# 32 unread TensorE products between the first normalisation and the first expert unit, and a new order of the work

**Profiler page.** One profiled execution on the slowest core, in us unless ns is written; L12 is line 12 of the kernel. 1 busy time (PEld: TensorE's weight loads), 2 busy tenths in 40 slices (PEclk: granted clock), 3 DMA queues, 4 the chain that ended last, 5 costly groups with the idle time before them and its releaser, 6 DMA issues.

```text
span 496.4 us, 8530 instructions; the slowest of 8 cores (486.0 to 496.4 us)
## 1 busy us (share of the span) xinstructions
PE 431.8 (87%) x1987; PEld 339.4 (68%) x1987; DVE 351.5 (71%) x881; ACT 317.9 (64%) x645; POOL 188.1 (38%) x188
## 2 busy tenths in 40 slices
PE   2756989999999987789779978999999998699897
PEld 2445757676778866687648747788888876466685
DVE  2876889888668755666845653788896886678674
ACT  1444767776677565667657635568775675388884
POOL 2433355555323311300430431257375565332543
PEclk9965899999999997789977985999999999599999
DMA  7930310021100180000110000522144110020601
GB/s 209 337 125 2 87 42 24 0 63 47 43 2 0 36 297 9 0 2 2 40 46 1 1 2 0 188 61 75 49 146 148 65 45 1 1 65 3 170 23 42
DMA packets 10833, 31.01 MB, mean 62 GB/s; under 512 B 1249, under 2 KB 1377, under 8 KB 9122
## 3 DMA queue, kind: packets, MB, share of 16 engines
q1 hardware_dynamic: 10786, 30.47, 19.7%
HBM read 29.81 MB, written 0.66 MB: 61 GB/s over the span
## 4 chain that ended last, share of the span: by engine, by line
PE 60%; DVE 15%; issue 9%; ACT 7%; DMA 5%; POOL 2%; DVEq 1%; SPq 0%; ACTq 0%; POOLq 0%
PE group_psum L922 7%; PE group_psum L1149 7%; PE group_psum L1150 6%; PE group_psum L1151 6%; PE group_psum L924 6%; PE group_psum L923 6%; PE group_psum L1376 3%; DVE group_work L1076 3%; PE group_psum L1396 2%; PE group_psum L550 2%; DMA x_all<-in_x 2%; PE group_psum L1382 2%; PE group_psum L704 1%; PE group_psum L1751 1%; PE group_psum L1830 1%
## 5 line engine op out<-in xcount | busy, mean ns | idle before, releaser
L1106 POOL TENSOR_TENSOR group_hid_low<-group_work,group_hid_high 128x512 fp32r<-128x512 f32 x88 | 120.5, 1375 | 197.8 <-ACT group_hid_high L1089 197.5
L1089 ACT ACTIVATE group_hid_high<-group_work 128x512 fp32r<-128x512 f32 x176 | 106.3, 626 | 28.5 <-DVE group_work L1076 21.4
L1039 ACT ACTIVATE group_psum<-group_psum,constants 128x512 f32<-128x512 f32 x80 | 52.0, 654 | 31.2 <-PE group_psum L924 30.7
L922 PE MATMUL group_psum<-tokens_high,big_high 128*128 128x512 f32 x128 | 55.8, 436 | 3.8 <-DVE group_work L1073 1.9
L1149 PE MATMUL group_psum<-group_hid_high,big_high 128*128 128x512 f32 x128 | 52.4, 409 | 1.4 <-DVE group_hid_low L1104 1.0
L924 PE MATMUL group_psum<-tokens_high,big_low 128*128 128x512 f32 x128 | 51.8, 405 | 0.0
L923 PE MATMUL group_psum<-tokens_low,big_high 128*128 128x512 f32 x128 | 51.6, 403 | 0.0
L1150 PE MATMUL group_psum<-group_hid_low,big_high 128*128 128x512 f32 x128 | 50.4, 394 | 0.0
L1151 PE MATMUL group_psum<-group_hid_high,big_low 128*128 128x512 f32 x128 | 50.3, 393 | 0.0
L1104 DVE SCALAR_TENSOR_TENSOR group_hid_low<-group_work,group_hid_high 128x512 fp32r<-128x512 f32 x56 | 41.8, 751 | 1.1 <-ACT group_hid_high L1089 1.0
L1076 DVE TENSOR_TENSOR group_work<-group_psum,small_high 128x512 f32<-128x512 f32 x40 | 27.5, 688 | 16.6 <-ACT group_psum L1039 8.3
(11 more groups left out here) (289 smaller groups left out, 1003.8 us busy)
## 6 DMA issues: line engine op xcount, KB each, us to landing
big_raw<-in_experts SPq DMA_DIRECT2D x8, 1024.0 KB, 12.0
small_raw<-group_rows SPq DMA_DIRECT2D x27, 256.0 KB, 3.5
small_high<-group_rows SPq DMA_DIRECT2D x27, 256.0 KB, 3.3
mid_raw<-in_lstm SPq DMA_DIRECT2D x2, 1024.0 KB, 21.9
mid_raw<-in_experts SPq DMA_DIRECT2D x2, 1024.0 KB, 6.1
small_raw<-in_experts SPq DMA_DIRECT2D x1, 1024.0 KB, 4.9
constants<-in_constants SPq DMA_DIRECT2D x1, 972.5 KB, 7.7
x_all<-in_x SPq DMA_DIRECT2D x2, 256.0 KB, 5.6
```

The costliest lines, as they stand in the source:

```text
L922: pe.matmul(bank, w.high[:, mix.first(k)], high_x, start=True, stop=False)
L1039: act.activation(mix.raw_hidden(k), mix.product(k), mix.layer.act, bias=mix.bias(k)).then_inc(mix.hid_ready, 1)
L1089: act.activation(mix.halves(k)[0], mix.hidden(k), ACT.Relu if mix.rectified[k] else ACT.Copy).then_inc(mix.high_ready, 1)
L1106: return engine.tensor_tensor(low, mix.hidden(k), high.bitcast(F32), ALU.subtract)
```

**Old kernel.**

- time, median of 3 runs: 497.5 us (lowest 496.42)
- profiled execution, its own time: 497.92 us
- its span on the slowest core (core 3): 496.4 us
- spans of the eight cores: 486.0 to 496.4 us
- mean granted TensorE clock of the cores: 0.917 (core 3) to 0.946
- TensorE busy: 431.8 us (87%)
- VectorE, ScalarE, GpSimd busy: 71%, 64%, 38%
- chain that ended last: TensorE, VectorE, issue, ScalarE, DMA: 60%, 15%, 9%, 7%, 5%

**Reference program.**

```
x = x + attention(_layernorm(x), adj)          # layer 0, softmax over masked h @ h.T
x = x + experts(_layernorm(x))                 # 8 experts, hidden 512, relu, top 2
x = x + convolutions_and_lstm(_layernorm(x))   # layer 1, LSTM over windows of 1 to 4 nodes
x = x + experts(_layernorm(x))                 # 8 experts, hidden 128, gelu, top 2
x = x + edge_attention(_layernorm(x))          # layer 2, 256 edges, 4 heads
x = x + experts(_layernorm(x))                 # 16 experts, hidden 256, relu, top 2
x = x + hops(_layernorm(x))                    # layer 3
x = x + experts(_layernorm(x))                 # 8 experts, hidden 256, gelu, top 2

h = act(x @ w1[e] + b1[e]); y = h @ w2[e] + b2[e]; out = out + combine[..., e:e + 1] * y
```

**Modification.** A new stage Warm waits once, and then issues products of the identity with 512 columns, read from one column of it, into a bank that nothing reads at that time. Eight such stages are placed; only the first has products (32), the other seven are a wait each. The first stage's bank is the first one of group 1, and its last product stands ahead of group 1's attention in the order. The string TURNS, now with the two new rows, is another one throughout. Row letters shift by two: `=` and `>` are the new rows. In the new string the 33 first `=` (one wait and 32 products) stand between tick 1 of group 0's first norm and tick 2 of its second norm (`A` is group 0's first chain: 4 ticks of norm, 15 of attention, 4 of norm, 11 of routing).

```diff
@@ -209,6 +209,11 @@
     def needs(self, t):
 
         return []
+
+    def all_needs(self, t):
+        return self.needs(t) + (self.warmed if t == 0 else [])
+
+    warmed = []
 
 
     def pe(self, pe, t):
@@ -1993,30 +1998,52 @@
                 .then_inc(self.ready, 1)
 
 
+class Warm(Stage):
+
+
+    def __init__(self, chip, bank, free, last, before=()):
+        self.chip, self.bank, self.free, self.last, self.before = chip, bank, free, last, list(before)
+        self.ticks = 1 + PRODUCTS[count_of(chip, "warms", 1)]
+
+    def needs(self, t):
+        return self.before if t == 0 else []
+
+    def pe(self, pe, t):
+        chip = self.chip
+        if t == 0:
+            pe.wait_ge(*self.free)
+            return
+        pe.matmul(self.bank, chip.ident_r[:, :], chip.ident_r[:, 0:1].to_broadcast([P, COLS]), start=True, stop=True)
+
+
 def ticks_of(*stages):
 
     return [(stage, t) for stage in stages for t in range(stage.ticks)]
 
 
-LETTERS = "ABCDEFGHIJKLMNOPQRSTUVWXYZabcdefghijklmnopqrstuvwxyz0123456789!#$%&()*+,-./:;<=>?@[]^_`{|}~"
-
-
-TURNS = ("@@A]ABA]]]AA]AA_^^AA_ABA]_^AAB]A]A]A^AA^]A^A]ABA]A]A[A[APAAP_A^^AAA^N^ABQNA^PNOPB^QMPLNMBMKLKBLJPMJM"
...
+LETTERS = "ABCDEFGHIJKLMNOPQRSTUVWXYZabcdefghijklmnopqrstuvwxyz0123456789!#$%&()*+,-./:;<=>?@[]^_`{|}~'"
+
+
+PRODUCTS = (32, 0, 0, 0, 0, 0, 0, 0)
+
+
+TURNS = ("]]_AA{=_=A=AA{A==AAB==__`_A_`AA`B=A==A=_A==A=_A====BA==`==`_===A=A===A_=A=__=B=A`AA^`A^`AABAPA`A_NPA"
+         "A`{NA`BPNPANO`BMMLLPKBQMQLKPNMJBJMPL|KMPLBNLM`J|QKKPJJKQMQMPLLNP`KMKJL{LJMPKNKJPJLBMLPJMKNLPM`MPBLJB"
...
 
 
 class Row:
@@ -2036,7 +2063,7 @@
     for letter in "".join(TURNS):
         row = rows[letter]
         stage, t = row.ticks[row.at]
-        before = stage.needs(t) + (row.after if row.at == 0 else [])
+        before = stage.all_needs(t) + (row.after if row.at == 0 else [])
         assert ended.issuperset(before), (row.name, t)
         order.append((stage, t))
         ended.add((stage, t))
@@ -2069,17 +2096,18 @@
         before = [[(x_loaded[0], 16)], [(x_loaded[1], 16)]]
         chains, parts = [], []
         ends = [(setup, 0), (setup, 0)]
-        mixtures, routings, lstms = [], [], []
+        mixtures, routings, lstms, attentions = [], [], [], []
         for layer in LAYERS:
             for g, side in enumerate(chip.sides):
                 norm = Norm(side, g, before[g])
                 if layer.n == 0:
                     stages = [Attention(side, norm)]
+                    attentions.append(stages[-1])
                 elif layer.n == 1:
                     stages = [Convolutions(side, norm)]
                     for p in range(1, SKIPS + 1):
                         stages.append(Lstm(side, g, p, lstm_split, stages[-1].done))
-                    lstms.append(stages[-1])
+                    lstms.append(stages[1:])
                     stages.append(AddHidden(side, g, stages[-1].done))
                 elif layer.n == 2:
                     stages = [Edges(side, norm, tables, routings[GROUPS - 1].done if g == 0 else None)]
@@ -2100,9 +2128,20 @@
                       [(mixture.scaled_ready, mixture.units + mixture.K) for mixture in (first, second)]),
                  Load(splits[2], ins["experts2"], [(mixture.down, mixture.K - 1) for mixture in (first, second)],
                       [(mixture.down_ready, mixture.units + mixture.K) for mixture in (first, second)]),
-                 Load(splits[3], ins["experts3"], [(lstm, lstm.ticks - 1) for lstm in lstms],
-                      [lstm.done for lstm in lstms])]
-        order = placed(chains + parts + [Row(f"load{n}", [load]) for n, load in enumerate(loads, 1)] + [
+                 Load(splits[3], ins["experts3"], [(steps[-1], steps[-1].ticks - 1) for steps in lstms],
+                      [steps[-1].done for steps in lstms])]
+        warms = [Warm(chip, chip.sides[1].psum[:, 0:COLS], (setup.identities, 1), attentions[1], [(setup, 1)]),
+                 Warm(chip, chip.down[1][:, :], mixtures[1].done, lstms[1][1], [(mixtures[1].tail, mixtures[1].tail.ticks - 1)])]
+        for g in range(GROUPS):
+            lstm = lstms[g][-1]
+            warms.append(Warm(chip, chip.down[g][:, :], lstm.done, mixtures[GROUPS + g].down, [(lstm, lstm.ticks - 1)]))
+        for n in range(1, 3):
+            for former, mixture in zip(mixtures[n * GROUPS:(n + 1) * GROUPS], mixtures[(n + 1) * GROUPS:]):
+                warms.append(Warm(chip, mixture.bank[:, :], former.done, mixture.down,
+                                  [(former.tail, former.tail.ticks - 1)]))
+        for warm in warms:
+            warm.last.warmed = [(warm, warm.ticks - 1)]
+        order = placed(chains + parts + [Row(f"warm{n}", warms[n::2]) for n in range(2)] + [Row(f"load{n}", [load]) for n, load in enumerate(loads, 1)] + [
             Row("setup", [setup]), Row("layer_one", [layer_one]),
             Row("tables", [tables], (setup, 1)),
             Row("split0", [splits[0]]),
@@ -2110,7 +2149,7 @@
             Row("split1", [lstm_split, splits[1]], [(first.up, 0), (tables, tables.ticks - 1)]),
             Row("hop_parts", [hop_parts], (tables, tables.ticks - 1)),
             Row("split2", [splits[2]], [(mixture.down, mixture.K - 1) for mixture in (first, second)]),
-            Row("split3", [splits[3]], [(lstm, lstm.ticks - 1) for lstm in lstms])])
+            Row("split3", [splits[3]], [(steps[-1], steps[-1].ticks - 1) for steps in lstms])])
         with nc.Block() as block:
             @block.sync
             def _(sp):
```

More of the change, by code:

```diff
@@ new lines @@
+LETTERS = "ABCDEFGHIJKLMNOPQRSTUVWXYZabcdefghijklmnopqrstuvwxyz0123456789!#$%&()*+,-./:;<=>?@[]^_`{|}~'"
+PRODUCTS = (32, 0, 0, 0, 0, 0, 0, 0)
+TURNS = ("]]_AA{=_=A=AA{A==AAB==__`_A_`AA`B=A==A=_A==A=_A====BA==`==`_===A=A===A_=A=__=B=A`AA^`A^`AABAPA`A_NPA"
+         "A`{NA`BPNPANO`BMMLLPKBQMQLKPNMJBJMPL|KMPLBNLM`J|QKKPJJKQMQMPLLNP`KMKJL{LJMPKNKJPJLBMLPJMKNLPM`MPBLJB"
+         "KLNP^MJKBPNJMPLKQ`KJ|^BMJMPBLNKP|LBQKJMLQBPBLMBJNMKJBPPKJLLKBNKJJMLKPMPBKBMJNLBPLJ`MMKL{PKNBJJBYKBLP"
+         "KMBBPMYLB|WJNWPM|LYBWKYBLPKYBJZZXJNWMKMLLYJVKJJKWVJVUTUVSUTIUIVYTVZITSYUCVUTTWSUSYVSCTYSVCUWUSYVTCVZ"
+         "YT{WCSYU|SUZCVTU|TYCSWSVCYVCTYU|VUWZCYSVYWTCUUSVTVCSYUCTUYCVTWSTVUCTUSTYCCCTVSYYW{USZCCVZVCUSCYTTCCU"
+         "SWYCCVVYSWSUTSCUVYTCCY{VCWSCU{YVUCUCTYTWSCVSCVTUTYCYSTUTCWVSSVCCCSUTSUTCSCCCRRRCD>CDCC?DCDCCDCDDCC|D"
+         "DC@@CCDDCCD||CDCDC~DCCD=CCDCDDDDCC~DCDCDDCDCDDCDDhCDCCCDDfhDCDDDfhCfDDCChfD|DDhgDhD|DeDgDedDfdDg@cD{"
+         "DeDcdgeDbDdDgcDfhbDDehDdcgDecbfDdgD~DeDbgcDfebdcD>bDbdcDbaDDaDaED=EDEEDDDDpDEEDEnpEDDEDEonpEnpmoEl~m"
+         "opkEmlnpo~mnEjopkEE~ljmEon~klmlEjnEkpkolEmknjljEkjom~ljEkEEjiEiEEEi>FEFEFFEFEE[FEEEE~FEEEFFxEEEFExFE"
+         "FvE~xvEFvw~yxFxuvtuxwFtysvrFsrututuyFsyuxuFrtsxFFvrtstrxuFsx@uFtFvFssxFturrrxFsF~ytu's~F'vtusxFy~yxF"
+         "tvrurFyutxxrs[r~FFFvuuxsttuFxstryFsxyFvyutFryrxsustFvxrsFutxrvFrFsr6Ftut4xuxt6Fv4uuF6xFtsrtFu64sx4s{"
+         "6t'5vs3y7rr77322u1x536420x1733sr3u71sr26y~036702xtvt102u437y66ux21}t4103~216t0360221s433r0v6x2161232"
+         "4rusut03x6rts12rv0su61tsr3r407sr032s61602131r7472610'13q2q3261006qq17q436234q0103q21664203072q636341"
+         "0q2670132G604G3=2210376G112G362041326G01107G64033211G0'0G{2G100'z'GGGzzGzzzzGGGzGz>GHGHHG(GHG(HHGG'G"
+         "HHH&H%%((%H%$()(H#%)$H)&)%#H$!!$$9H#$9((#H!H%!$%#H##H)9'H9(!$H;9%/H#!!;/9$(H;H(!%9H;#:9$/./#!-.%;,<-"
+         "$(;<:./.)+/<%(.,.-$#+;,9!%(;$-/.-,++</!-,;%,.+/);-$#./.(<,%9;-/+-$!-,<;.(/++#-.#-;<9!%/,;/+.9,!.9-;#"
+         ",+-$,/;,++,+.!9/.#9+--!,,9+8+88***",)
```

**Forecast.** Where the products go in, a chain of small steps bounds the kernel, not TensorE. Delay of 0.5 us less 1.5 and 2.1 us from the clock sums to -3.1 us: 494.4 us, range 487 to 501.

**Outcome.** Faster: a run takes 2.4% less time than it did.

The changed kernel takes 484.88 us (median of 4 runs, 484.31 to 485.25) against 496.96 us of the kernel before in the same comparison (median of 4). The ratio is 0.976, with a 95% interval of 0.974 to 0.979: 2.4% faster. Ratios and intervals here leave out executions in the chip's slower state (one of the four before, at 535.68 us; the other three have a median of 496.42 us) and the medians don't, so a ratio can differ a little from the quotient of two medians.

A forecast was written before the change was run, and what follows sets the result against it.

The forecast's parts named there:

- the last term of the sum: Whole kernel: the new order and seven waits without products, priced at zero, with some 5 us of spread either way.
- The forecast's reason for a lead to survive: After 60 us: TensorE is nearly always busy, so a lead won earlier should survive; no size given.
- -1.5 us for the attention's batches: Group 0's attention: at the full clock its last product batch (2.06 us) and the probabilities' turning (1.1 us) lose half.
- -2.1 us for half of what lies behind: Routing transposes, gate products, weight transposes and early expert products: a clock that holds gives 4.2 us, half of it counted.
- +0.5 us for delay: Group 0's first chain: perhaps 0.5 us of the 32 products' TensorE time delays real work.
- The cost of the products: Before the routing's transposes: 32 products cost 7.4 to 13.4 us of TensorE time, nearly all in its idle gaps.
- The opposite side: Later layers: seven waits and new order open TensorE gaps of about 1 us each, clock falls as before: 504 us.

**Why the prediction was wrong.**

The forecast was 494.4 us in a range of 487 to 501, within 2% at 0.81; the measured time is 484.88 us. The main cause of the gain is the new order of the whole program, not the 32 products: with the products left out and the new order kept the kernel takes 484.35 us, 2.6% under the kernel before, and with the products put alone into the old order it takes 497.7 us, a ratio to the kernel before of 0.9985 (0.994 to 1.003).

**The step that failed** is the last term of the sum, which put the reordering of the whole program at nothing: "I price that at zero, with some 5 us of spread either way". It is worth 12 us in the median core, in three stretches, of which the first two come to some 9 us and the third to 3:

- *Before 53 us, 4.2 us.* The largest piece is the routing of group 0. TensorE waited 3.31 us for VectorE ahead of the transposes of the routing weights, and 0.23 us in the new order. Two VectorE operations on this path, of 128x8 and 128x64 elements, took 1.09 and 1.00 us beside two GpSimd operations, and take 0.17 and 0.23 us in the new order, where GpSimd starts only behind them. Moving one GpSimd chunk of the weights' split in the old order, and with it the GpSimd operation queued behind it, gave them 0.17 and 0.23 us too and 1.6 us of lead; but the lead was down to 0.3 us some 13 us later, behind another stretched VectorE operation, and the kernel took 495.51 us against 497.65 us, a ratio of 0.997 (0.994 to 1.001). Another 0.69 us was a VectorE split placed between the steps of the routing; in the new order it stands behind them. The clock comes back sooner also without products: 15.4 us at the low level before 55 us instead of 18.8 us in the median core; why was not taken apart.
- *From 53 to 121 us, 5.0 us.* The first mixtures. With the new order in this stretch alone the kernel takes 493.12 us against 497.65 us, a ratio of 0.989 (0.984 to 0.995). TensorE waited in many pieces, most of 0.2 to 0.6 us and one of 1.7 us on three of the cores, for VectorE's biasing, scaling and splitting. The median core has 12 such gaps in the kernel before and 3 in the new order, and its idle time falls from 5.0 to 2.5 us. Each gap costs some 0.24 us more than its idle time: the first product behind it takes 0.47 us instead of 0.40, and the last one ahead of it is waited out for its 0.40 us, where in a row the next starts after 0.23. From 85 us to 115 us these waits are gone, at a full clock on both sides. Which of the many moved ticks does how much was not taken apart.
- *From 188 to 207 us, 3 us.* The LSTM of layer 1. With the new order up to 115 us and the old one behind it the kernel takes 487.34 us, and this part of the lead is missing. Between 160 and 230 us the new order without products has 5.1 us at the low clock, the kernel before 8.5 us and the one with the old order here 10.2 us. In the stretch itself, in the median core, idle time falls by 1.1 us and the time at the low level by 3.4 us (from 5.1 to 1.7), which at half speed is worth 1.7 us at most. Whether the clock stays up because the gaps are shorter, and which moved ticks do it, was not tested: the order of this part makes the 3 us, and the way it does so is open.

The first two could be read in the profile before. A 128x8 operation of 1.10 us stood in the chain of waits, six times as long as the 0.17 us of the subtraction on 128x8 elements in the same routing:

```profile
42.02 0.17 DVE L780 TENSOR_TENSOR group_shifted<-group_top 128x8 f32<-128x8 f32 x1
...
44.44 1.09 DVE L798 TENSOR_TENSOR group_pair<-group_pair,group_inverse 128x8 f32<-128x8 f32 x1
```

And TensorE's waits on the slowest core from 53 to 121 us come to 4.9 us. The forecast used neither. That a reordered program is worth its own term, priced by the waits it can remove, was the missed step. The order doesn't avoid collisions: summed over the program, VectorE operations run some 26 us over their undisturbed length (the shortest tenth of each line and shape in the kernel before) with the new order and some 23 us before, in the median core. It puts more of them where TensorE doesn't wait. The forecast's reason for a lead to survive, that TensorE is nearly always busy after 60 us, held for most of the new order's lead but not for the 1.6 us of the one moved chunk, which went in a wait at 62 us.

The Trainium skill, "SBUF — State Buffer", section "SBUF: two separate sides", says that VectorE, when it reads two SBUF inputs against a GpSimd operation that reads SBUF, and GpSimd share a port pair that is "an **exclusive lock**, not a bandwidth split", and that the later one waits. The trace agrees: both stretched operations have two SBUF inputs and end within 0.08 us of the GpSimd operation beside them.

**The products, predicted -1.5 us for the attention's batches, -2.1 us for half of what lies behind, +0.5 us for delay.** The first was right in size on the slowest core: the last attention batch fell from 2.06 to 1.13 us and the four transposes that turn the probabilities from 1.09 to 0.63 us. On other cores there was less to win, as five of the eight had 0.63 us for these transposes before already. The changed kernel leads its twin without products by 1.2 us in the median core from 50 us to the end; that is one execution of each, and two executions with the same start differ by 0.4 us in one case and 1.3 us in another at 50 us, so the size of this lead is not firm. The products also halved two batches that the forecast left out: the eight at 17.80 us fell from 2.05 to 1.13 us and the four at 19.64 us from 1.06 to 0.60 us, on nearly every core alike. The second term, for what lies behind, gave nothing: the last product ends at 33.6 us, TensorE then waits 2.08 us, the window from 36 to 42 us has clock 0.50 as before, and its batches take 1.60 and 1.85 us as before. Nor does the 1.2 us show in the time, which is the slowest core's: 484.88 us with products, 484.35 us without, with ratios to the kernel before of 0.976 (0.974 to 0.979) and 0.974 (0.967 to 0.982). In the old order no lead is left at 53 us: that kernel is 0.4 us behind, in an execution whose TensorE began 0.8 us later, and the 3.3 us wait for VectorE is still there. What the products delay, put at 0.5 us, was not measured by itself.

The Trainium skill, "TensorE: Matmul & The Clock Gate", section "What's actually happening", has the clock set by how busy the engine has been of late. The trace agrees in this: 8.5 us at the low level before 55 us with the products, 15.4 us without, in the same order.

**The cost of the products** was estimated at 7.4 to 13.4 us of TensorE time in idle gaps. That held: the unread products took 10.2 us in the median core, and the idle time before the first expert product is 14.7 us with them and 19.0 us without, in the same order.

**The opposite side**, 504 us through seven further waits and new gaps, didn't come: the kernel without products has the same seven waits and takes 484.35 us.

**What to carry to other kernels.**

When a diff carries a new order beside its named change, price the two apart, and run them apart first: here two runs settled it. Read the longest small operations in the chain of waits: one far above another of its shape may be held up by a neighbour, and the engine to look at is then one that isn't in the chain. A lead won by removing one wait can go in the next stage, as the 1.6 us did here; compare the traces at equal progress and see at which stage it goes.

**What was not expected of the hardware.**

- A VectorE operation on 128x8 elements took 1.09 us instead of 0.17 us beside a GpSimd operation on 128x512, in all eight cores of the kernel before alike. It ended when the GpSimd operation did, so the price was the rest of that operation and not a share of the small one.
- 32 unread products halved the time at the low clock before 55 us (15.4 to 8.5 us) and moved the time of the kernel by nothing that can be measured (484.35 to 484.88 us).
- The granted clock reads 0.98 from 30 to 36 us of the kernel after, and 0.50 in the next window, where TensorE is busier (5.22 us against 3.92): a record of full clock ahead of a gap doesn't say that the work behind it gets it.
- The granted clock reads 1.00 up to 24 us in the kernel before (core 3) and in the kernel after (core 2), and yet the same batches take nearly twice as long in the first:

```profile
17.80 2.05 PE L588 MATMUL group_psum<-group_work 128*128 128x128 f32 x8 [1.03 <-ACT group_work L609]
19.64 1.06 PE L550 MATMUL group_psum<-constants,group_work 128*128 128x128 f32 x4
...
18.99 1.13 PE L593 MATMUL group_psum<-group_work 128*128 128x128 f32 x8 [0.18 <-ACT group_work L614]
19.96 0.60 PE L555 MATMUL group_psum<-constants,group_work 128*128 128x128 f32 x4
```

The first clock record of a core lies at 21.2 to 24.3 us in the kernel before and at 15.0 to 18.7 us in the kernel after, and a stretch without a record reads 1.00. So the clock of the first 20 us is to be read from the lengths of the batches, and the sums of time at the low level leave that stretch out.
